# GpSimd takes the products with C in pairs, the products with B of three states in place, and sums trail by four

### What is the reference?

```python
def _mamba(u, in_proj_w, conv_w, conv_b, x_proj_w, dt_proj_w, dt_proj_b, A_log, D):
    ...
    dbc = xc @ x_proj_w.T
    dt = dbc[:, :dt_rank]
    Bm = dbc[:, dt_rank:dt_rank + D_STATE]
    Cm = dbc[:, dt_rank + D_STATE:]
    delta = jax.nn.softplus(dt @ dt_proj_w.T + dt_proj_b)
    A = -jnp.exp(A_log)
    def step(h, t):
        d, b, c, xt = t
        h = h * jnp.exp(d[:, None] * A) + (d * xt)[:, None] * b[None, :]
        return (h, h @ c)
    ...
    y = ys + xc * D
    y = y * jax.nn.silu(z)
```

### What does the change do?

`POOL_B` goes from two states (10, 15) to three (6, 12, 15), and GpSimd makes their products at steps 2, 8 and 14. These are written over the rows of B in `cc`, and the buffer `dbp` and the waits that guarded it go. GpSimd's products with C are made at odd steps for the states n-1 and n in one instruction of 1024 columns. TensorE adds state n-4 in step n, where it added state n-3. A tile then has 13 multiplies on VectorE in place of 14, 8 product instructions of double width on GpSimd in place of 16, and 3 products with B in place of 2.

```diff
-LAG = 3
+LAG = 4
-POOL_B = (10, 15)
-AT_STEP = {2: 0, 10: 1}
+POOL_B = (6, 12, 15)
+AT_STEP = {2: 0, 8: 1, 14: 2}
...
-        dbp = sb("dbp", [P, NB, TB])
...
-                if not first:
-                    sp.wait_ge(dbp_done, (tau - 1) * NB)
                 sp.dma_start(cc[par][:, S:S + NB, :].rearrange("p n t -> p (n t)"),
...
                 pool.wait_ge(b_in[par], count * 16)
-                if not first:
-                    pool.wait_ge(scan_done, (g - 1) * S + POOL_B[k] + 1)
-                pool.tensor_tensor(dbp[:, k, :], cc[par][:, S + k, :], du[par][:, :], ALU.mult).then_inc(dbp_done, 1)
+                pool.tensor_tensor(cc[par][:, S + k, :], cc[par][:, S + k, :], du[par][:, :],
+                                   ALU.mult).then_inc(dbp_done, 1)
...
-                if n % 4 == 0:
+                if n % 2 == 0:
+                    return
+                if n % 4 == 1:
                     pool.wait_ge(c_in[par][n // 4], count * 16)
                 pool.wait_ge(scan_done, c + 1)
                 if not first or n >= 8:
                     pool.wait_ge(sum_mm, c - 7)
-                pool.tensor_tensor(pr[:, n % 8, :], h[:, n, :], cc[par][:, n, :], ALU.mult).then_inc(prod_done, 1)
+                pair = slice((n - 1) % 8, (n - 1) % 8 + 2)
+                pool.tensor_tensor(pr[:, pair, :], h[:, n - 1:n + 1, :], cc[par][:, n - 1:n + 1, :], ALU.mult)\
+                    .then_inc(prod_done, 2)
...
-                            step(n, g, s, None, False)
+                            step(n, g, s, b * PAIRS + i + 1, False)
...
-                    decay, inp = bbank[n % 4][:, :], dbp[:, POOL_B.index(n), :]
+                    decay, inp = bbank[n % 4][:, :], cc[par][:, S + POOL_B.index(n), :]
```

### What did one profiled run look like?

How to read it: one execution, slowest core, us unless ns; L and a number is a source line. 1 busy time by engine, 2 the same in 40 slices (tenths; PEclk the granted TensorE clock), 3 DMA queues, 4 the chain that set the end, 5 groups by cost and what they waited for, 6 DMA issues and landing times.

```text
span 11407.6 us, 162764 instructions
## 1 busy us (share of the span) xinstructions
PE 10573.4 (93%) x35816; PEld 3792.4 (33%) x35816; DVE 9564.1 (84%) x12496; ACT 7762.7 (68%) x12782; POOL 8098.8 (71%) x6558
## 2 busy tenths in 40 slices
PE   4999999999999899999999999999999999999998
PEld 1333333333333233333333333333333333333333
DVE  4555555555554599999999999999999999999999
ACT  2444344343443588888888888888888888888888
POOL 7242240431400399999999999999999999999999
PEclk9999999999999999999999999999999999999999
DMA  2011010110100244444444444444444444444444
GB/s 62 7 29 33 3 33 11 25 33 3 33 3 3 99 175 175 183 183 173 178 184 180 173 180 184 177 173 183 184 175 175 183 183 173 178 184 181 173 180 184
DMA packets 408765, 1435.32 MB, mean 126 GB/s; under 512 B 180386, under 2 KB 180514, under 8 KB 268198
## 3 DMA queue, kind: packets, MB, share of 16 engines
q1 hardware_dynamic: 408486, 1431.85, 33.7%
HBM read 1380.04 MB, written 51.62 MB: 126 GB/s over the span
## 4 chain that ended last, share of the span: by engine, by line
DVE 24%; issue 24%; PE 8%; ACT 5%; POOL 3%; DVEq 2%; POOLq 0%; ACTq 0%; DMA 0%; SPq 0%
DVE bbank L1131 11%; DVE h L1152 10%; POOL e L1028 3%; PE vbank L1335 2%; PE vbank L1334 2%; PE ybank L1386 2%; DVE qn L1121 2%; ACT L1209 1%; ACT sz L1206 1%; PE ubank L1338 1%; PE bbank L1376 1%; ACT da L1276 1%; ACT so L1244 1%; DVE dl L1110 1%; DVE yb L1117 1%
## 5 line engine op out<-in xcount | busy, mean ns | idle before, releaser
L1062 POOL TENSOR_TENSOR pr<-h,cc 128x512 f32<-128x512 f32 x4109 | 5159.1, 1271 | 539.8 <-DVE h L1152 539.4
L1152 DVE TENSOR_TENSOR_SCAN h<-da,h,bbank 128x512 f32<-128x512 f32 x3596 | 4504.6, 1264 | 0.0
L1386 PE MATMUL ybank<-pr,m_small 128*128 128x512 f32 x8212 | 4141.7, 595 | 0.3 <-POOL pr L1062 0.3
L1276 ACT ACTIVATE da<-dl,a 128x512 f32<-128x512 f32 x3599 | 2445.8, 713 | 148.3 <-DVE dl L1110 138.5
L341 DVE TENSOR_REDUCE mpart<-s 128x1 f32<-128x512 f32 x2048 | 1353.4, 685 | 1378.7 <-PE s L634 1371.2
L584 ACT ACTIVATE prob<-st 128x512 f32<-128x512 f32 x2048 | 1112.2, 595 | 1997.9 <-PE st L768 1972.1
L1131 DVE TENSOR_TENSOR bbank<-bbank,du 128x512 f32<-128x512 f32 x3597 | 2423.8, 674 | 4.9 <-POOL du L1032 2.1
L1376 PE MATMUL bbank<-bcs,selb 96*128 96x512 bf16 x3598 | 1387.4, 386 | 476.3 <-DVE h L1152 462.8
L1386 PEld LDWEIGHTS ybank<-pr,m_small 128*128 128x128 f32 x8212 | 1519.6, 191 | 829.6 <-POOL pr L1062 379.1
L283 POOL TENSOR_TENSOR qm<-qf,qh 128x512 bf16<-128x512 f32 x56 | 65.0, 1160 | 2060.9 <-ACT qh L559 2060.9
L657 PE MATMUL ob<-prob,vv 128*64 128x512 f32 x4096 | 1104.7, 618 | 1.8 <-ACT prob L584 1.8
(11 more groups left out here) (159 smaller groups left out, 12670.7 us busy)
## 6 DMA issues: line engine op xcount, KB each, us to landing
cc<-c_rows SPq DMA_DIRECT2D x1032, 1024.0 KB, 8.0
cc<-c_rows SPq DMA_DIRECT2D x258, 512.0 KB, 11.5
upw<-up SPq DMA_DIRECT2D x260, 256.0 KB, 10.3
xin<-x SPq DMA_DIRECT2D x128, 512.0 KB, 6.6
out<-ot SPq DMA_DIRECT2D x256, 128.0 KB, 2.3
zw<-zn_tokens SPq DMA_DIRECT2D x780, 32.0 KB, 10.5
c_rows<-crows SPq DMA_DIRECT2D x258, 36.0 KB
zn_tokens<-znb SPq DMA_DIRECT2D x64, 128.0 KB, 2.0
```

Of the source, the lines that this page charges most:

```text
L1062: pool.tensor_tensor(pr[:, n % 8, :], h[:, n, :], cc[par][:, n, :], ALU.mult).then_inc(prod_done, 1)
L1152: dve.tensor_tensor_scan(h[:, n, :], decay, inp, h[:, n, TB - 1:TB], ALU.mult, ALU.add).then_inc(scan_done, 1)
L1276: act.activation(to, dl[par][:, :], ACT.Exp, scale=a[:, n:n + 1]).then_inc(da_done, 1)
L1386: pe.matmul(ybank[:, :], w("ident"), pr[:, n % 8, :], start=False, stop=(n == S - 1))\
```

### How long did it take before?

| what | value |
|---|---|
| median of 3 runs | 11404.2 us |
| the profiled execution, its own time | 11409.48 us |
| its span in the profile | 11407.6 us |
| VectorE busy over the span | 9564.1 us (84%) |
| GpSimd busy over the span | 8098.8 us (71%) |
| ScalarE busy over the span | 7762.7 us (68%) |
| TensorE busy over the span | 10573.4 us (93%) |
| a window of one tile, 8006.16 to 8035.77: VectorE, GpSimd, ScalarE, TensorE busy | 29.16, 27.74, 24.71, 27.12 us of 29.61 |
| granted TensorE clock in that window | 1.00 |
| decay of one state, ScalarE, mean | 713 ns |
| multiply with B in PSUM, VectorE L1131, mean | 674 ns |

### Did it help?

Slower: a run takes 14.7% more time than it did.

The changed kernel takes 13077.44 us (median of 4 runs, 13072.27 to 13081.48) against 11402.94 us before (4 runs). The ratio is 1.1467, 95% interval 1.145 to 1.1484: 1,674.5 us more, or 6.54 us for each of the 256 tiles. That is the direction and the path of the forecast, but 57 us above the end of its range.

The account below looks back on a forecast made before the run. VectorE, busy for nearly all of a 29.5 us tile, would wait for ScalarE's decay and GpSimd's queue; scan 15 ends at 35.1. Growth of 5.5 to 5.6 us, about 1,420 us over 256 tiles, gives 12,800 us, range 12,500 to 13,020.

Parts of the forecast that it names:

- two waits inside the tile: On VectorE: scan 6 waits for ScalarE's late decay, scan 15 for GpSimd's queue; the tile grows by 5.5 to 5.6 us.
- GpSimd's queue after scan 7: On GpSimd: pairs at about 2.45 us and five singles at 1.25 take 16.05 us, so scan 15 can start at 33.9.
- The start of scan 6: On VectorE: behind ScalarE's long block and late decay, scan 6 starts about 14.7 us after scan 15, before 11.7.
- the tile before: State space stage of the kernel before: its 256 tiles repeat every 29.5 us, the distance of two scans of state 15.
- The longer lag of the sums does not lie on this path: On TensorE: adding each state's product one step later was claimed to lie off the path of the two waits.
- The aside: Even with scan 6 on time, scan 7 would end at 14.1 and GpSimd's same queue would give a 31.5 us tile.
- The strongest way to the other side: GpSimd's pairs far below 2.36 us and ScalarE's block earlier: only VectorE's multiply is saved, 11,250 us; chance of faster 0.03.

### Why was the prediction right or wrong?

The changed kernel takes 1,674 us more than the one before (13077.4 against 11402.9 us), 6.54 us for each of the 256 tiles, because VectorE, which works nearly without a pause before, now waits twice in every tile. It waits ahead of scan 6 (its scan of state 6) for ScalarE's decay of that state, and ahead of scan 15 for the product with B that stands last in GpSimd's queue.

- **The main cause, two waits inside the tile: right.** The forecast said that moving state 6 to GpSimd puts its decay behind ScalarE's long block, and that the pairs and the product with B of state 15 queue up on GpSimd ahead of scan 15. With the decay of state 6 made early the changed kernel took 12201.0 us, with the product of state 15 ahead of the pair 12-13 it took 12520.2 us, with both 11552.6 us, against 13077.4 us. Removing both waits gives back 1,525 of the 1,674 us lost. This includes what the clock cost, since the mean clock was 0.992 then and 0.956 in the changed kernel.
- **GpSimd's queue after scan 7, forecast at 16.05 us: too long.** It was 15.4 us (8039.77 to 8055.17), because a pair takes 2.31 us in a full queue and not 2.45. With the hand-overs at both ends, 0.14 us and 0.13 us, scan 15 starts 15.7 us after the end of scan 7.
- **The start of scan 6, forecast at 14.7 us after the end of scan 15: too early, and this is the step that failed.** Start to start, scan 15 to 6 took 17.06 us on average, so 15.8 after its end. The forecast took TensorE's part, from scan 15 to the convolution that opens ScalarE's block, as long as before. But the new waits leave TensorE idle for up to 3.0 us, and its granted clock then fell in about every second tile (0.65 in the stretch behind, 1.00 in the same stretch of the next tile), which doubled the spacing of the convolution's matmuls from 0.85 to 1.70 us. In the trace after, 50 of 111 tiles have scan 6 1.7 us later than tiles of 34.8 us (17.8 against 16.1), and the clock had fallen ahead of scan 6 in these 50 alone; 6 have a decay of state 12 late, which costs 1.2 us. That is 50/111 x 1.7 + 6/111 x 1.2 = 0.83 us a tile, 212 us. Tiles without it are 34.8 and 35.2 us; a mean of 35.0 is 5.7 above 29.3, times 256 gives 12,860 us, inside the range. With the decay of state 6 made early, TensorE's wait was 2.7 to 2.8 us in all of 123 tiles, the clock fell in 61, and these were 1.7 us longer than the others. A kernel with both waits in which the clock never fell was not reached: three and then five matmuls a tile whose results are not read, put into TensorE's waits, gave 13081.5 and 13029.5 us, since the clock fell in another wait and the filling could hold TensorE up itself.
- **Two small terms.** Even at full clock scan 6 starts 14.8 and 15.2 us after the end of scan 15 (two kinds of tile in turn), where the forecast's terms give 14.3 and 15.2. In the first kind, with one decay fewer ahead of it, ScalarE's block waits 0.25 us for TensorE's next product (`ubank`), about half of the difference. And the tile before was taken as 29.5 us from one interval; tiles of 29.1 and 29.5 us alternate there, the mean is 29.30, which is 50 us over the run.
- **"The longer lag of the sums does not lie on this path": right for the changed kernel, where ScalarE is late at scan 6 anyway, but not in general.** On the kernel before, pairs and lag alone cost 0.66% (11480.3 against 11404.6 us), through a wait of 0.48 us a tile for the last sum. The trace puts it on the lag and not on the pairs: the last product was ready 3.95 us before TensorE came to it. With both large waits removed the same wait, 0.64 us, and 0.65 us for the decay of state 12 keep the kernel at 11552.6 us, above the time before.
- **The aside, a tile of 31.5 us if scan 6 were on time: right only at full clock.** With the early decay the shortest tile was 31.59 us, the mean 32.43, at a mean clock of 0.975.
- The strongest way to the other side needed pairs far cheaper than 2.36 us; they took 2.353 us.

### What carries over to other kernels?

When work moves to another engine, look at where every input of it is made: here the multiply moved, but the decay moved too, from four steps ahead to its own step, behind eleven microseconds of other work. A state may take that late place only where its engine has nothing long just ahead; states 10 and 15 had such places (at most 0.45 us were waited for 10), 6 had not. And when a forecast adds a wait to a chain that passes through TensorE, give the matmuls behind the wait a second price, at half the clock.

### What did the runs show of the hardware that was not expected?

- In the changed kernel TensorE's granted clock fell in 50 tiles after a wait of 2.98 to 3.02 us and held in 61 after one of 1.30 to 2.17 us. With the decay of state 6 made early it fell after 61 of 123 waits of 2.68 to 2.79 us and held after the other 62, so the length of that one wait does not settle it. With five filling matmuls a tile it also fell after shorter waits close together (1.33 and 0.52 us with a few matmuls between). The kernel before has 1.00 between 5000 and 9000 us of its trace, the changed kernel 0.95.
- A GpSimd product of 1024 columns takes 2353 ns and one of 512 columns 1271 ns, so 1082 ns for 512 more columns, or 2.1 ns a column, and about 190 ns once. Halving the number of instructions saved only 0.15 us a pair in a full queue (2.31 against 2 x 1.23). The Trainium skill, page "GPSIMD Engine Reference", section "3.1 Elementwise — side-by-side cycle accounting", has about 2.6 cycles an element at 1.2 GHz for two inputs, an estimate of 2.2 ns a column; the trace agrees.
- The same table load of ScalarE comes ahead of the wait for the convolution in one of the two tiles of the loop's body and behind it in the other, where ScalarE's block starts 1.4 us later (4.48 against 3.06 us after the end of scan 15, both at full clock). Of this 0.4 us is left at scan 6, as in the first kind the block then waits for TensorE (0.36 and 0.25 us). So tiles of 34.8 and 35.2 us come out of one program. In the kernel before the load falls the same two ways, and scan 6 starts 12.99 us after scan 15 in both.
